# Attention's three input products in split fp32r passes, both low parts on GpSimd, and a new order on all engines

## Chip, cores and metric

One core of a Trainium2 chip runs the whole program. The time is device microseconds of that core for one execution; smaller is better. The median of three runs of the kernel before is 3992.88 us (3990.99 to 3996.99).

## What is computed

Four layers run in sequence on a tensor of 16 sequences of 512 tokens with 128 channels: a retention layer, a mixture of experts, a linear-attention layer of eight blocks, and a local-attention layer. Only the third is touched. Each of its eight blocks does this (shortened):

```python
q, k, v = x @ Wq + bq, x @ Wk + bk, x @ Wv + bv      # 128 -> 128 each
Q, K = elu(q) + 1, elu(k) + 1
KV, Ksum = sum(K * v, tokens), sum(K, tokens)
V = Q * KV / (Q * Ksum + EPS_Z)
x = layernorm(gelu(V @ Wo + bo) + x) * ln1_s + ln1_b
h = gelu(x @ Wf1 + bf1)                               # 128 -> 512
x = layernorm(gelu(h @ Wf2 + bf2) + x) * ln2_s + ln2_b
```

All of it is in fp32.

## The kernel before

`l1_attention` keeps all 16 sequences in SBUF as `xw` (channels on partitions, 512 tokens along the row). One **step** handles one sequence at eight different stages at once: sequence `at` has its key, query and value products made, `at-1` its elementwise work on keys and queries, `at-3` its output product, `at-4` its first layer norm, `at-5` the wide product with `Wf1`, `at-6` the product with `Wf2` and its residual, `at-7` its second norm. There are 16 steps a block and 8 blocks, 128 in all, with no drain between blocks: of each block's 16 steps nine (sequences 7 to 15) run in a loop on every engine (`Fori(HEAD, B)`), seven (0 to 6) stand as straight code, and an outer loop goes over the blocks.

Nothing schedules this: each engine runs its instructions in the order in which `step` writes them, and semaphores say when one may start. An engine that waits holds up all that stands behind it in its own order. These are the pieces that the prediction speaks of (lines of the kernel before):

- TensorE: 16 pieces a step. Eight are fp32 products of 128x128 by 128x512 (each shows as two MATMUL instructions): four of `second_product` (L270), one with `Wo` (L306), and key, query and value (L293, L295, L328). Four are `first_product(f)` with `Wf1`, made by `split_matmul` in three fp32r passes (L44 to L46): weight high by data low, weight low by data high, high by high. Four groups of four 128x128 transposes (L255) bring data to token rows and back: of `y1` (into bank T1), of `xn1`, of `y2` (into bank T2), of `xn2`.
- VectorE: `layer_stats` (L70, L75) reads the transposed bank; `norm` (L416) normalises it, for the second norm ("norm2") and the first ("norm1"); L436 makes the attention value `qv`; L445 makes K ("kk"), from two SBUF tensors; L451 to L454 small coefficients ("va"); L458 ("e") one 512-wide operation on `ex` in place; L461 and L470 the products with K and with Q; L467 writes the scaled first norm to `xw`; L476 casts it to fp32r (`x1_hi`), and L424 subtracts that from it (`x1_lo`) at the head of the next step.
- ScalarE: a table load (L347), two exponentials, two Relus, a logarithm and another exponential, a second table load (L372), and the Gelus: `ffo` (L386), four `hid` (L380), `att` (L398), and L393, which writes `xw`.
- GpSimd: for each of the two norms a small `a_ve` and a power `a_rstd` on 128x4 (L498, L500), and the two residual additions on 128x512, `y2` (L511, after `ffo`) and `y1` (L515, after `att`).
- SyncE's queue: the next block's weights, each load behind a wait for the last reader of the old ones.

In the rows of the profile buffer numbers and part prefixes are left out, so that `x1_hi` and `x_hi` both read `a_x_hi`, and `y1` and `y2` both read `a_y`.

Of the kernel before, what the change touches and what calls it, by code (L numbers as in the profile page):

```python
# [78 lines left out]
def l1_attention(nc, ctx, g, w):  # L79
# [130 lines left out]
    def _(sp):  # L210
# [23 lines left out]
        with sp.Fori(0, A_BLOCKS - 1) as b:  # L234
            sp.wait_ge(w_f1_split, b + 1)
            load_f1(b + 1)
            sp.wait_ge(v_mm, done(b * B + (B - 1)))
# [4 lines left out]
            load_f(b + 1)

    @block.tensor
    def _(pe):
# [12 lines left out]
        def step(blk, n):  # L258
# [48 lines left out]
            if there[5]:  # L307
                first_product(2)
            if there[4]:
                pe.wait_ge(xn1_done, done(at - 4))  # L310
                transposes(T1, [xn1[:, c, :] for c in range(C)], u1_mm)
            if there[5]:
                first_product(3)
            if there[6]:
                pe.wait_ge(y2_done, done(at - 6))
                pe.wait_ge(x_done, at + (B - 6))
                transposes(T2, [y2[:, c * P:(c + 1) * P] for c in range(C)], t2_mm)
# [1933 lines left out]
```

## Time and profile before

| | us |
|---|---|
| median of 3 runs | 3992.88 |
| profiled execution, its own time | 3994.43 |
| span of the profiled execution | 3992.6 |
| of it, the layer touched (856 to 2383 us) | 1527 |
| TensorE busy in the layer | 1485.43 |
| ScalarE busy in the layer | 1398.72 |
| VectorE busy in the layer | 1371.48 |
| GpSimd busy in the layer | 747.89 |

The mean granted clock of TensorE over the span is 0.95, and 0.99 in the layer. An engine's busy time adds up the stretches in which at least one of its instructions ran; an instruction that stands blocked after its start counts as busy too. The start of one instruction to the start of the next behind it on the same engine is the time for which it really held its engine, since ends overlap with the next start.

### The profile page before, as it was taken

How to read it: one execution, taken by the hardware profiler on the slowest of the kernel's cores; microseconds unless marked ns; L12 is line 12 of the kernel's file. 1: busy time of each engine (PE TensorE's matmuls, PEld its weight loads, DVE VectorE, ACT ScalarE, POOL GpSimd, SP SyncE). 2: the span in 40 equal slices, each digit the busy share in tenths (PEclk: the TensorE clock that was granted, in tenths of full speed). 3: DMA queues.
4: the chain of work that ended last, by engine and by line, in shares of the span. 5: the costliest groups of instructions: out<-in, count | busy, mean ns of one | idle time of the engine just before them, and what ended most of it. 6: DMA issues, size and time to landing. Idle time of an engine off the chain costs nothing. (4 is left out here: it accounts for less than half of the span.)

```text
span 3992.6 us, 94580 instructions
## 1 busy us (share of the span) xinstructions
PE 3526.3 (88%) x25712; PEld 2417.4 (61%) x25713; DVE 3201.2 (80%) x10898; ACT 3005.0 (75%) x6251; POOL 1800.6 (45%) x2013
## 2 busy tenths in 40 slices
PE   7999609539999999999999986999998989999987
PEld 5777509415555555555555554777775567777754
DVE  6888505449989999898999976988896788988876
ACT  2333405459999999999999966999996489999934
POOL 2222260444544555454545545555552155555512
PEclk9999859769999999999999998999998999999988
DMA  1000122110000000000000000000000000000001
GB/s 32 11 11 10 50 95 63 49 32 0 9 0 9 2 7 2 7 2 7 3 6 3 3 1 24 0 0 0 0 0 12 2 5 0 0 0 0 0 0 43
DMA packets 62083, 49.57 MB, mean 12 GB/s; under 512 B 8749, under 2 KB 54770, under 8 KB 61810
## 3 DMA queue, kind: packets, MB, share of 16 engines
q1 hardware_dynamic: 57842, 39.70, 3.2%
q0 software_dynamic: 4096, 8.40, 0.7%
q14 instruction: 110, 0.90, 0.1%
q8 instruction: 35, 0.57, 0.1%
HBM read 30.24 MB, written 17.83 MB: 12 GB/s over the span
## 5 line engine op out<-in xcount | busy, mean ns | idle before, releaser
L270 PE MATMUL bank<-a_hid,a_w_f 128*128 128x512 f32 x1024 | 524.8, 595 | 0.0
L923 ACT ACTIVATE l_pb<-l_sm,l_nmx,l_rs 128x128 f32<-128x128 f32 x1024 | 495.7, 499 | 0.0
L380 ACT ACTIVATE a_hid<-bank,a_cols 128x512 f32<-128x512 f32 x512 | 348.1, 687 | 74.1 <-PE bank L46 70.7
L416 DVE TENSOR_SCALAR a_xn<-bank,a_mv,a_rstd 128x128 f32<-128x128 f32 x1024 | 347.9, 402 | 15.8 <-POOL a_rstd L500 6.5
L44 PE MATMUL bank<-a_x_lo,a_w_f_hi 128*128 128x512 f32 x512 | 341.7, 667 | 18.2 <-DVE a_x_lo L424 14.8
L500 POOL TENSOR_TENSOR a_rstd<-a_ve,a_mhalf 128x4 f32<-128x4 f32 x256 | 321.3, 1255 | 21.3
L498 POOL TENSOR_SCALAR a_ve<-a_mv 128x4 f32<-128x4 f32 x256 | 73.0, 285 | 438.1 <-DVE a_mv L75 438.1
L1025 DVE CUSTOM_DVE_ANT_0 l_sm<-bank,l_band 128x128 f32<-128x128 f32 x1024 | 234.2, 284 | 22.5 <-PE bank L796 21.2
L511 POOL TENSOR_TENSOR a_y<-a_ffo,xw_all 128x512 f32<-128x512 f32 x128 | 188.8, 1475 | 138.4 <-ACT a_ffo L386 138.3
L515 POOL TENSOR_TENSOR a_y<-a_att,xw_all 128x512 f32<-128x512 f32 x128 | 164.9, 1289 | 183.8 <-ACT a_att L398 183.8
L1016 DVE TENSOR_TENSOR l_ra<-bank,l_tab 128x512 f32<-128x512 f32 x256 | 175.5, 685 | 84.0 <-ACT l_sq L944 81.1
L70 DVE BATCH_NORM_STATS2 a_st<-bank 128x6 f32<-128x128 f32 x1024 | 226.5, 283 | 17.1 <-PE bank L255 17.0
L270 PEld LDWEIGHTS bank<-a_hid,a_w_f 128*128 128x128 f32 x1024 | 175.3, 191 | 74.1 <-issue 62.7
L1176 POOL TENSOR_TENSOR l_rs<-l_ss,l_mhalf 128x8 f32<-128x8 f32 x128 | 213.4, 1667 | 10.6
L1174 POOL TENSOR_SCALAR l_ss<-l_ss 128x16 f32<-128x16 f32 x128 | 34.0, 265 | 405.2 <-DVE l_ss L1066 405.2
L1166 POOL TENSOR_TENSOR l_rs<-l_ss,l_mhalf 128x8 f32<-128x8 f32 x128 | 210.3, 1643 | 0.0
L44 PE MATMUL bank<-l_w_qkv_lo,l_hs_hi 128*128 128x512 f32 x384 | 190.9, 497 | 21.4 <-POOL l_hs_lo L1154 21.0
L923 ACT ACTIVATION_READ_ACCUMULATOR l_pb<-l_sm,l_nmx,l_rs 128x1 f32 x1024 | 207.6, 203 | 0.0
L806 PE MATMUL bank<-l_vw,l_pt 128*64 128x64 f32 x2048 | 170.3, 226 | 39.1 <-ACT l_pt L949 37.2
L45 PE MATMUL bank<-a_x_hi,a_w_f_lo 128*128 128x512 f32 x512 | 202.6, 396 | 0.0
L46 PE MATMUL bank<-a_x_hi,a_w_f_hi 128*128 128x512 f32 x512 | 202.4, 395 | 0.0
L806 PEld LDWEIGHTS bank<-l_vw,l_pt 128*64 128x64 f32 x2048 | 138.4, 137 | 86.0 <-issue 86.0
(288 smaller groups left out, 11205.9 us busy)
## 6 DMA issues: line engine op xcount, KB each, us to landing
x_sorted<-nr_zeros SPq DMA_DIRECT2D x8, 576.0 KB, 6.6
ex_xin<-x_sorted SPq DMA_DIRECT2D x72, 64.0 KB, 1.8
y_sorted<-ex_yo SPq DMA_DIRECT2D x72, 64.0 KB, 1.6
l_xt<-in_L_attn_hidden_states SPq DMA_DIRECT2D x64, 64.0 KB, 1.8
a_w_f<-in_L_attn_Wf SPq DMA_DIRECT2D x16, 256.0 KB, 2.8
out_x<-n_xn SPq DMA_DIRECT2D x16, 256.0 KB, 2.3
ex_w<-in_L_ffn_W SPq DMA_DIRECT2D x8, 256.0 KB, 4.5
l_w_qkv<-in_L_ffn_wqkv SPq DMA_DIRECT2D x2, 768.0 KB, 4.6
```

What stands on the lines that cost most here:

```text
L44: pe.matmul(out, lhs[0], rhs[1], start=True, stop=False)
L45: pe.matmul(out, lhs[1], rhs[0], start=False, stop=False)
L70: last = dve.bn_stats(stats[:, c, :], x[:, c, :])
L270: return pe.matmul(bank[:, F, :], w_f2[:, f, :], hid[:, f, :], start=(f == 0), stop=(f == FT - 1))
L380: act.activation(hid[:, f, :], bank[:, H + f % 2, :], ACT.Gelu_apprx_tanh, bias=col_f1(b, f)).then_inc(h_done, 1)
L416: last = dve.tensor_scalar(dst[:, c, :], tiles(src)[:, c, :], mv[:, i, c, 0:1], rstd[:, i, c:c + 1], ALU.subtract, ALU.mult)
L500: pool.tensor_tensor(rstd[:, i, :], ve[:, i, :], mhalf[:, :], ALU.pow).then_inc(rs_s, 1)
L806: mm = pe.matmul(bank[v * L_WIN:(v + 1) * L_WIN, O, h], pt[:, half, k, v * L_WIN:(v + 1) * L_WIN], values_of[:, cc, h], start=True, stop=True)
L923: a = act.activation(pb[:, c % 2, h, :], sm[:, h, :], ACT.Exp, bias=nmx[:, h:h + 1], scale=rs[:, cc, h:h + 1], accum_out=psum[:, c % 2, h: ...
L1025: x = dve.tensor_tensor_reduce(sm[:, h, :], bank[:, S0 + r, k * P:(k + 1) * P], allowed, 1.0, MASKED * 2, ALU.add, ALU.max, mx[:, h:h + 1])
L1166: pool.tensor_tensor(rs[:, c1, 0:L_HEADS], ss[:, 0:L_HEADS], mhalf[:, 0:L_HEADS], ALU.pow).then_inc(rs_done, 1)
L1176: pool.tensor_tensor(rs[:, c, L_HEADS:], ss[:, L_HEADS:], mhalf[:, 0:L_HEADS], ALU.pow).then_inc(rsk_done, 1)
```

## The change

The products with Wq, Wk and Wv become split products like those with Wf1. For that, new buffers and semaphores: `w_qkv_hi`, `w_qkv_lo` and, for the data of the current sequence, `x_hi`, `x_lo` (one buffer each).

- VectorE casts `xw` of sequence `at` to `x_hi` near the head of its step, and at a block's first step casts the 128x384 weights to `w_qkv_hi` and subtracts to `w_qkv_lo`.
- GpSimd makes both low parts, `x1_lo` (moved from VectorE, now first in its step) and `x_lo` (between its two norms' powers).
- TensorE: the value product goes to the head of the next step, `first_product(1)` ahead of the key product, `first_product(3)` ahead of the transposes of `xn1`, the transposes of `y2` behind `second_product(0)`, the query product to the end of the step. The key product waits for `x_split` in place of `x_done`.
- ScalarE: Relu of the key first, then the logarithm, the key's exponential, the exponential of `zz`, the query's exponential and Relu.
- VectorE: the small coefficients move to the head of the step; kk and e now stand ahead of norm1; the product with Q stands ahead of the write of `xw`.
- SyncE's queue: the load of the next Wq, Wk, Wv goes ahead of that of Wf1 and waits for the weights' split in place of the block's last value product.

The core of the diff:

```diff
+    w_qkv_hi, w_qkv_lo = sb("w_qkv_hi", [P, 3, D], F32R), sb("w_qkv_lo", [P, 3, D], F32R)
+    x_hi, x_lo = sb("x_hi", [P, T], F32R), sb("x_lo", [P, T], F32R)
...
         with sp.Fori(0, A_BLOCKS - 1) as b:
+            sp.wait_ge(w_qkv_split, b + 1)
+            load_a(b + 1)
             sp.wait_ge(w_f1_split, b + 1)
             load_f1(b + 1)
-            sp.wait_ge(v_mm, done(b * B + (B - 1)))
-            load_a(b + 1)
...
+            def input_product(bk, i):
+                return split_matmul(pe, bank[:, bk, :], (w_qkv_hi[:, i, :], w_qkv_lo[:, i, :]), (x_hi[:, :], x_lo[:, :]))
+
+            if there[1]:
+                pe.wait_ge(kv_done, done(at - 2))
+                input_product(VB, 2).then_inc(v_mm, 1)
...
+                pe.wait_ge(x_split, done(at))
                 pe.wait_ge(ek_done, done(at - 1))
-                pe.matmul(bank[:, KB, :], w_qkv[:, 1, :], x, start=True, stop=True).then_inc(k_mm, 1)
-                pe.wait_ge(eq_done, done(at - 1))
-                pe.matmul(bank[:, QB, :], w_qkv[:, 0, :], x, start=True, stop=True).then_inc(q_mm, 1)
-            if there[5]:
-                first_product(1)
+                input_product(KB, 1).then_inc(k_mm, 1)
...
             if there[0]:
-                pe.wait_ge(kv_done, done(at - 1))
-                pe.matmul(bank[:, VB, :], w_qkv[:, 2, :], x, start=True, stop=True).then_inc(v_mm, 1)
+                pe.wait_ge(eq_done, done(at - 1))
+                input_product(QB, 0).then_inc(q_mm, 1)
...
-            if there[5]:
-                dve.wait_ge(x1_hi_done, done(at - 5))
-                dve.tensor_tensor(x1_lo[:, :], xw[:, seq(n, 5), :], x1_hi[:, :].bitcast(F32), ALU.subtract).then_inc(x1_split, 1)
...
+            if there[0]:
+                dve.wait_ge(x_done, at + 1)
+                dve.wait_ge(v_mm, done(at - 1))
+                apart(dve, g)
+                dve.tensor_copy(x_hi[:, :], xw[:, seq(n, 0), :]).then_inc(x_hi_done, 1)
+                if isinstance(n, int) and n == 0:
+
+                    dve.wait_ge(wa_in, (blk + 1) * 48)
+                    dve.tensor_copy(w_qkv_hi[:, :, :], w_qkv[:, :, :]).then_inc(w_qkv_hi_done, 1)
+                    dve.wait_ge(w_qkv_hi_done, blk + 1)
+                    dve.tensor_tensor(w_qkv_lo[:, :, :], w_qkv[:, :, :], w_qkv_hi[:, :, :].bitcast(F32), ALU.subtract).then_inc(w_qkv_split, 1)
...
         def step(blk, n):
             at = blk * B + n
+            if has(blk, n, 5):
+                pool.wait_ge(x1_hi_done, done(at - 5))
+                pool.tensor_tensor(x1_lo[:, :], xw[:, seq(n, 5), :], x1_hi[:, :].bitcast(F32), ALU.subtract).then_inc(x1_split, 1)
             if has(blk, n, 7):
                 rs(1, mv2_done, ve2_done, rs2_done, done(at - 7))
+            if has(blk, n, 0):
+                pool.wait_ge(x_hi_done, done(at))
+                pool.tensor_tensor(x_lo[:, :], xw[:, seq(n, 0), :], x_hi[:, :].bitcast(F32), ALU.subtract).then_inc(x_split, 1)
             if has(blk, n, 4):
                 rs(0, mv1_done, ve1_done, rs1_done, done(at - 4))
```

Where the order moves, three places count. First VectorE in the middle of the looped step, from the value `qv` (L436, after the change L460) to the product with K (L461, then L476). Before:

```order
L436 TENSOR_SCALAR a_qv<-a_zz,a_nva,a_va 128x512
L416 TENSOR_SCALAR a_xn<-bank,a_mv,a_rstd 128x128 [waits a1_u1_mm,a1_rs1_done]
L416 TENSOR_SCALAR a_xn<-bank,a_mv,a_rstd 128x128 x3
L443 REGISTER_ALU
L444 REGISTER_ALU [waits a1_ek_done]
L445 ISA [waits a1_kv_done]
L445 SCALAR_TENSOR_TENSOR a_kk,a_ksum<-a_ex,a_re 128x512
L451 ISA [waits a1_coef]
L451 RECIPROCAL a_rks<-a_rks 128x1
```

There norm1 (L416) stands ahead of kk (L445), and the coefficients behind it. The same stretch of VectorE after the change:

```order
L460 TENSOR_SCALAR a_qv<-a_zz,a_nva,a_va 128x512
L465 ISA [waits a1_kv_done,a1_ek_done]
L465 SCALAR_TENSOR_TENSOR a_kk,a_ksum<-a_ex,a_re 128x512
L468 TENSOR_SCALAR a_ex<-a_ex 128x512 [waits a1_eq_done]
L471 REGISTER_ALU [waits a1_rs1_done]
L423 TENSOR_SCALAR a_xn<-bank,a_mv,a_rstd 128x128 [waits a1_u1_mm]
L423 TENSOR_SCALAR a_xn<-bank,a_mv,a_rstd 128x128 x3
L476 ISA [waits a1_v_mm,a1_k_done]
L476 SCALAR_TENSOR_TENSOR a_junk,a_kvsum<-bank,a_cols,a_kk 128x512
```

kk and e now stand ahead of norm1 (L416, then L423), the coefficients are gone from here. Second, GpSimd's whole looped step before:

```order
L498 TENSOR_SCALAR a_ve<-a_mv 128x4 [waits a1_mv2_done]
L500 TENSOR_TENSOR a_rstd<-a_ve,a_mhalf 128x4 [waits a1_ve2_done]
L496 REGISTER_ALU
L498 TENSOR_SCALAR a_ve<-a_mv 128x4 [waits a1_mv1_done]
L500 TENSOR_TENSOR a_rstd<-a_ve,a_mhalf 128x4 [waits a1_ve1_done]
L509 REGISTER_ALU
L511 ISA [waits a1_t2_mm,a1_ff_done]
L511 TENSOR_TENSOR a_y<-a_ffo,xw_all 128x512
```

Only the two small pairs stand ahead of `y2` (L511) there. GpSimd's looped step up to the wait for the same addition (L530) after the change:

```order
L519 TENSOR_TENSOR a_x_lo<-xw_all,a_x_hi 128x512
L509 REGISTER_ALU
L511 TENSOR_SCALAR a_ve<-a_mv 128x4 [waits a1_mv2_done]
L513 TENSOR_TENSOR a_rstd<-a_ve,a_mhalf 128x4 [waits a1_ve2_done]
L523 REGISTER_ALU
L524 ISA [waits a1_x_hi_done]
L524 TENSOR_TENSOR a_x_lo<-xw_all,a_x_hi 128x512
L509 REGISTER_ALU
L511 TENSOR_SCALAR a_ve<-a_mv 128x4 [waits a1_mv1_done]
L513 TENSOR_TENSOR a_rstd<-a_ve,a_mhalf 128x4 [waits a1_ve1_done]
L528 REGISTER_ALU
L530 ISA [waits a1_t2_mm,a1_ff_done]
```

Two 128x512 subtractions now stand in the queue ahead of `y2`. Third, the end of TensorE's looped step before, from the transposes of `xn1` on:

```order
L255 MATMUL bank<-ident_sb,a_xn 128x128 [waits a1_xn1_done]
L255 MATMUL bank<-ident_sb,a_xn 128x128 x3
L264 REGISTER_ALU
L44 MATMUL bank<-a_x_lo,a_w_f_hi 128x512 [waits a1_h_done]
L45 MATMUL bank<-a_x_hi,a_w_f_lo 128x512
L46 MATMUL bank<-a_x_hi,a_w_f_hi 128x512
L316 REGISTER_ALU [waits a1_y2_done]
L255 MATMUL bank<-ident_sb,a_y 128x128 [waits a1_x_done]
L255 MATMUL bank<-ident_sb,a_y 128x128 x3
L270 MATMUL bank<-a_hid,a_w_f 128x512 [waits a1_h_done,a1_att_done]
L328 MATMUL bank<-xw_all,a_w_qkv 128x512 [waits a1_kv_done]
```

A split product, the transposes of `y2` and two fp32 products follow there. The end of TensorE's looped step after the change, from the same transposes on:

```order
L259 MATMUL bank<-ident_sb,a_xn 128x128 [waits a1_xn1_done]
L259 MATMUL bank<-ident_sb,a_xn 128x128 x3
L274 MATMUL bank<-a_hid,a_w_f 128x512 [waits a1_h_done,a1_att_done]
L259 MATMUL bank<-ident_sb,a_y 128x128 [waits a1_x_done,a1_y2_done]
L259 MATMUL bank<-ident_sb,a_y 128x128 x3
L44 MATMUL bank<-a_x_lo,a_w_qkv_hi 128x512 [waits a1_eq_done]
L45 MATMUL bank<-a_x_hi,a_w_qkv_lo 128x512
L46 MATMUL bank<-a_x_hi,a_w_qkv_hi 128x512
```

The fourth split product is now ahead of these transposes, and a split query product ends the step where an fp32 value product did.

## Rows read from the trace of the kernel before

**Rows 1.** Busy time by stretch, the layer: PE, PEld, DVE, ACT, POOL, then clock and DMA.

```profile
856.00:2383.00 1527.00, 1485.43 (x5633) 874.89 (x5633) 1371.48 (x4884) 1398.72 (x1922) 747.89 (x768) 0.99 0.02 5
```

**Rows 2.** Timeline, TensorE in looped steps: start, length, engine, line.

```profile
1500.96 0.40 PE L46 MATMUL bank<-a_x_hi,a_w_f_hi 128*128 128x512 f32 x1
1501.19 1.02 PE L270 MATMUL bank<-a_hid,a_w_f 128*128 128x512 f32 x2
1502.05 1.02 PE L293 MATMUL bank<-xw_all,a_w_qkv 128*128 x2
...
1504.46 0.60 PE L255 MATMUL bank<-ident_sb,a_xn 128*128 128x128 f32 x4
1504.90 1.02 PE L306 MATMUL bank<-a_qv,a_w_o 128*128 x2
...
1516.31 1.02 PE L306 MATMUL bank<-a_qv,a_w_o 128*128 x2
...
1528.01 1.02 PE L306 MATMUL bank<-a_qv,a_w_o 128*128 x2
```

**Rows 3.** Timeline, VectorE in one looped step.

```profile
1499.57 0.69 DVE L424 TENSOR_TENSOR a_x_lo<-xw_all,a_x_hi 128x512 fp32r<-128x512 f32 x1 [0.41 <-issue]
1500.18 0.88 DVE L70 BATCH_NORM_STATS2 a_st<-bank 128x6 f32<-128x128 f32 x4
...
1501.51 1.35 DVE L416 TENSOR_SCALAR a_xn<-bank,a_mv,a_rstd 128x128 f32<-128x128 f32 x4
1502.77 0.54 DVE L436 TENSOR_SCALAR a_qv<-a_zz,a_nva,a_va 128x512 f32 x1
...
1504.67 1.33 DVE L445 SCALAR_TENSOR_TENSOR a_kk<-a_ex,a_re 128x512 f32<-128x512 f32 x1
...
1506.42 0.42 DVE L458 TENSOR_SCALAR a_ex<-a_ex 128x512 f32<-128x512 f32 x1
1506.75 0.74 DVE L461 SCALAR_TENSOR_TENSOR a_junk<-bank,a_cols,a_kk 128x512 f32<-128x512 f32 x1
...
1510.95 0.69 DVE L424 TENSOR_TENSOR a_x_lo<-xw_all,a_x_hi 128x512 fp32r<-128x512 f32 x1 [0.40 <-issue]
```

**Rows 4.** Timeline, a straight step: TensorE behind the transposes of y1, VectorE's first read.

```profile
1274.27 1.02 PE L270 MATMUL bank<-a_hid,a_w_f 128*128 128x512 f32 x2
...
1274.47 0.89 DVE L70 BATCH_NORM_STATS2 a_st<-bank 128x6 f32<-128x128 f32 x4 [0.29 <-PE bank L255]
```

**Rows 5.** Timeline, the same straight step: VectorE and GpSimd on SBUF.

```profile
1278.96 0.68 DVE L445 SCALAR_TENSOR_TENSOR a_kk<-a_ex,a_re 128x512 f32<-128x512 f32 x1
1279.02 1.75 POOL L511 TENSOR_TENSOR a_y<-a_ffo,xw_all 128x512 f32<-128x512 f32 x1 [1.39 <-ACT a_ffo L386]
...
1279.76 1.04 DVE L453 TENSOR_TENSOR a_va<-a_kvsum,a_rks 128x1 f32<-128x1 f32 x1
```

**Rows 6.** By line, over all steps: count, shortest, median and longest in ns.

```profile
L453 DVE TENSOR_TENSOR a_va<-a_kvsum,a_rks x128: 158/160/1210, 872.7 to 2342.7; - x72, 128x1 f32<-128x1 f32 x56
```

**Rows 7.** By line: the cast x1_hi on VectorE.

```profile
L476 DVE CAST a_x_hi<-xw_all x128: 411/418/657, 892.1 to 2362.0; 128x512 fp32r x72, 128x512 fp32r<-128x512 f32 x56
```

**Rows 8.** Timeline, ScalarE and the GpSimd addition y2 in looped steps.

```profile
1496.96 1.28 ACT L347 ACT_TABLE_LOAD   x1
...
1503.31 0.69 ACT L386 ACTIVATE a_ffo<-bank,a_cols 128x512 f32<-128x512 f32 x1
...
1504.18 1.27 POOL L511 TENSOR_TENSOR a_y<-a_ffo,xw_all 128x512 f32<-128x512 f32 x1 [0.83 <-ACT a_ffo L386]
...
1507.36 0.39 PE L46 MATMUL bank<-a_x_hi,a_w_f_hi 128*128 128x512 f32 x1
...
1507.98 0.69 ACT L380 ACTIVATE a_hid<-bank,a_cols 128x512 f32<-128x512 f32 x1 [0.43 <-PE bank L46]
```

**Rows 9.** By line: GpSimd's subtraction with an fp32r result in the last layer.

```profile
L1154 POOL TENSOR_TENSOR l_hs_lo<-l_y,l_hs_hi x128: 455/460/466, 2448.0 to 3763.3; 128x128 fp32r<-128x128 f32 x128
```

**Rows 10.** By line: the subtraction in VectorE's split of the Wf1 weights.

```profile
L482 DVE TENSOR_TENSOR a_w_f_lo<-a_w_f,a_w_f_hi x8: 691/692/693, 892.8 to 2198.8; 128x512 fp32r<-128x512 f32 x8
```

More of the change, by code:

```diff
@@ L311, in step @@
                 transposes(T1, [xn1[:, c, :] for c in range(C)], u1_mm)
-            if there[5]:
[L313 to L317, printed above, removed]
             if there[5]:
@@ L325, in step @@
                 second_product(0, at - 5)
+            if there[6]:
+                pe.wait_ge(y2_done, done(at - 6))
+                pe.wait_ge(x_done, at + (B - 6))
+                transposes(T2, [y2[:, c * P:(c + 1) * P] for c in range(C)], t2_mm)
             if there[0]:
-                pe.wait_ge(kv_done, done(at - 1))
-                pe.matmul(bank[:, VB, :], w_qkv[:, 2, :], x, start=True, stop=True).then_inc(v_mm, 1)
+                pe.wait_ge(eq_done, done(at - 1))
+                input_product(QB, 0).then_inc(q_mm, 1)
         block_loop(pe, step)
@@ L361, in step @@
             if there[1]:
[L362 to L366 removed]
+                act.activation(ex[:, 1, :], bank[:, KB, :], ACT.Exp, bias=col("bk", b)).then_inc(ek_done, 1)
             if there[3]:
@@ L370, in step @@
                 act.activation(zz[:, :], zz[:, :], ACT.Exp, bias=ln_eps_z, scale=-1.0).then_inc(z_done, 1)
+            if there[1]:
+                act.wait_ge(q_mm, done(at - 1))
+                act.wait_ge(q_done, done(at - 2))
+                apart(act, g)
+                act.activation(ex[:, 0, :], bank[:, QB, :], ACT.Exp, bias=col("bq", b))
+                act.activation(re[:, 0, :], bank[:, QB, :], ACT.Relu, bias=col("bq", b)).then_inc(eq_done, 1)
             if exps and (not isinstance(blk, int) or blk or n > 2):
@@ L436, in step @@
                 dve.tensor_scalar(qv[:, seq(n, 3), :], zz[:, :], nva[:, old], va[:, old], ALU.mult, ALU.add).then_inc(v_done, 1)
-            if there[4]:
-                dve.wait_ge(rs1_done, done(at - 4))
-                dve.wait_ge(u1_mm, done(at - 5))
-                norm(T1, xn1, 0, xn1_done)
             if there[1]:
@@ L446, in step @@
                                          op0=ALU.min, op1=ALU.add, accum_out=ksum[:, one]).then_inc(k_done, 1)
-            if there[2]:
-                j, two = at - 2, bass.ds(seq(n, 2), 1)
-                dve.wait_ge(coef, done(j))
-                apart(dve, g)
-                dve.reciprocal(rks[:, two], rks[:, two]).then_inc(rec, 1)
-                dve.wait_ge(rec, done(j))
-                dve.tensor_tensor(va[:, two], kvsum[:, two], rks[:, two], ALU.mult)
-                dve.scalar_tensor_tensor(out=nva[:, two], in0=kvsum[:, two], scalar=-1.0,
-                                         in1=rks[:, two], op0=ALU.mult, op1=ALU.mult).then_inc(va_done, 1)
-            if there[1]:
                 dve.wait_ge(eq_done, done(at - 1))
                 dve.tensor_scalar(ex[:, 0, :], ex[:, 0, :], 1.0, -1.0, ALU.min, ALU.add).then_inc(e_done, 1)
+            if there[4]:
+                dve.wait_ge(rs1_done, done(at - 4))
+                dve.wait_ge(u1_mm, done(at - 5))
+                norm(T1, xn1, 0, xn1_done)
+            if there[1]:
                 dve.wait_ge(k_done, done(at - 1))
@@ L463, in step @@
                 dve.tensor_scalar(rks[:, one], ksum[:, one], TINY, None, ALU.max).then_inc(coef, 1)
+                dve.wait_ge(e_done, done(at - 1))
+                dve.scalar_tensor_tensor(out=qv[:, seq(n, 1), :], in0=ex[:, 0, :], scalar=1.0, in1=re[:, 0, :],
+                                         op0=ALU.add, op1=ALU.add).then_inc(q_done, 1)
             if there[4]:
@@ L490, in _ @@
     def _(pool):
-        for s in (y1_done, y2_done, ve1_done, ve2_done, rs1_done, rs2_done):
+        for s in (y1_done, y2_done, ve1_done, ve2_done, rs1_done, rs2_done, x1_split, x_split):
             pool.sem_inc(s, BEGIN)
```

34 lines of the change are left out of this document (17 added, 17 removed).

## The prediction, made before the changed kernel ran

> **What bounds the kernel now.** I read the busy times of the layer first. The change touches nothing outside its 1527 us, and within it TensorE is busy for 97%, ScalarE for 92%, VectorE for 90%, GpSimd for 49%, at a clock of 0.99 [rows 1]. Three engines are nearly full, so shares don't name the bound; the timeline of one step does. On TensorE I take start-to-start times: an fp32 product holds it for 0.86 us (1501.19 to 1502.05), one fp32r pass for 0.23 (1500.96 to 1501.19), so a split product for 0.69 to 0.70, and four transposes for 0.44 (1504.46 to 1504.90) [rows 2]. A step has eight fp32 products, four split ones and four transpose groups: 6.88 + 2.80 + 1.76 = 11.44, and the step from one output product to the next takes 11.41 [rows 2]. TensorE is therefore the bound there. But the next looped step takes 11.70 (1516.31 to 1528.01), and the looped steps alternate so: 11.56 on average. In them VectorE is the bound: its step is 11.38 (1499.57 to 1510.95), of which 0.65 is kk stretched from 0.68 to 1.33, and 0.40 is idle at the loop's edge [rows 3, 5]. When kk is stretched more, TensorE waits. So 56 straight steps are bound by TensorE at 11.41, and 72 looped ones by both.
>
> What stretches kk is the third thing to see. In the straight step kk starts at 1278.96, `y2` on GpSimd at 1279.02; `y2` then takes 1.75 rather than 1.27, and va, next on VectorE with two SBUF inputs, takes 1.04 rather than 0.16, ending with `y2` [rows 5, 6, 8]. The two engines exclude each other: the one that comes second stands still. From kk's end at 1279.64 to va's free start (1280.80 less 0.16) `y2` held the way for 1.0 us.
>
> **The change, part by part.** *TensorE*: three products at 0.86 become three at 0.70, 0.48 less; the new sum is 5 x 0.86 + 7 x 0.70 + 1.76 = 10.96. The value product at the head of the next step only moves.
>
> *VectorE*: `x1_lo` leaves (0.61, 1499.57 to 1500.18), a cast comes (0.33, as e of the same size and length, 1506.42 to 1506.75) [rows 3, 7]. Without blocking the looped step was 11.38 - 0.65 = 10.73 and becomes 10.45; a straight one, without the edge, 10.05.
>
> *GpSimd*: two subtractions of 128x512. The 128x128 one with an fp32r result takes 0.46 [rows 9]; `y2` of the same size as ours takes 1.27 [rows 8], and I take that. GpSimd's 748 us are 5.8 a step, and become 8.4 of 11, so it is no bound by work. Each subtraction could block VectorE for 1.0, or nothing. I price both at nothing: `x1_lo` starts when the cast x1_hi is done, while VectorE reads statistics from PSUM, and `x_lo` starts behind the power of norm2, while VectorE is in statistics and norm2, all of it from PSUM; norms on PSUM are the cover, and it costs 1.0 a step each if that cover is gone.
>
> *The order.* kk and e now stand ahead of norm1, and TensorE needs norm1 for its transposes of `xn1`. Set zero at the end of the transposes of `y1`. VectorE starts its statistics 0.20 later [rows 4]; then 1.33 to norm2, 1.26 to `qv`, about 0.5 to kk [rows 3], so kk runs from 3.29 and e may start at 3.89 to 3.97. `y2` needs `ffo`, which needs `second_product(3)`: on TensorE 0.86 + 0.70 + 0.86 = 2.42, then 0.39 to ScalarE (from the end of a pass's slot at 1507.59 to 1507.98), 0.69 for `ffo` and 0.18 to GpSimd (1504.00 to 1504.18) [rows 2, 8]. So `y2` comes at 3.67, in the middle of kk, and is queued when e comes. I take it that the one queued first goes first, as in the row where `y2` went ahead of va. Then e waits for 1.0, and norm1 with it: 0.20 + 1.33 + 1.26 + 0.5 + 0.68 + 1.0 + 0.33 + 1.37 + 0.15 = 6.82 until TensorE's transposes of `xn1`, and from their start to zero of the next step 0.44 + 0.86 + 0.44 + 0.70 + 0.70 + 0.86 + 0.44 = 4.44. The step is 11.26. VectorE alone in a looped step needs 10.45 + 1.0 = 11.45, which is later: these 72 steps fall from 11.56 to 11.45 only.
>
> If ScalarE were late, `y2` would come behind e and nothing would block. From the start of the last `hid` to the next `ffo` it needs 0.70 + 6.35 = 7.05 (1496.96 to 1503.31 for the second term; the new order has the same operations) [rows 8]. In a step of 10.96 `hid` starts at 6.52 + 0.39 = 6.91, so `ffo` at 13.96 - 10.96 = 3.00 and `y2` at 3.87, against e at 3.89 to 3.97: a tie. In a step of 11.4 ScalarE has time to spare, `y2` is at 3.67, and the blocking keeps itself up. So I let half of the straight steps escape: their mean is (11.26 + 10.96) / 2 = 11.11. The looped ones, entered behind a block's edge where VectorE is late, stay at 11.45.
>
> The Trainium skill's page "SBUF — State Buffer", section "Who interferes with whom", says that VectorE and GpSimd share one pair of SBUF ports as an exclusive lock, taken by operations with two SBUF inputs and by fast single-input casts and scalar operations alike, and that issue order decides who blocks. The trace agrees for two inputs (va, 0.16 to 1.04); of casts it shows one in 128 at 0.66 rather than 0.42 [rows 6, 7]. By that rule e blocks, and the sum is the one above; were e free of the lock, the first rival's.
>
> *Weights and queues.* At a block's first step VectorE splits 128x384: three quarters of the cast's 0.42 and of the subtraction's 0.69 plus a wait, about 0.9 [rows 7, 10]; where VectorE has time to spare some of it hides. I take 0.7 x 8 = 5.6, and 1.0 for the first block's fill. The loads moved ahead on SyncE's queue have a whole block of 16 steps: nothing. The new wait of the key product for `x_split` holds up all of TensorE behind it. Its turn comes at 0.86 + 0.70 + 0.86 + 0.70 = 3.12; `x_lo` starts behind norm2's power, which norm2 itself wants at 1.53, and takes 1.27, so it is done by 2.80: nothing, and one for one what it is later than 3.12 if not.
>
> **Sum** against the profiled execution's 3994.43: looped 72 x (11.56 - 11.45) = 7.9, straight 56 x (11.41 - 11.11) = 16.8, less 6.6: 18 faster, 3976.3. That execution lies 1.55 above the median, so **3975**.
>
> **Rivals.** *First, e is not held up* (VectorE, which follows kk at once, goes ahead of the queued `y2`, or e doesn't stand in GpSimd's way at all). Then TensorE is the bound everywhere at 10.96: 56 x 0.45 + 72 x 0.60 = 68.4, less 6.6, gives 3932.6, on the median 3931. For it: the tie above, and no row that shows GpSimd getting in between two operations of VectorE that follow at once. Against it: va's row.
>
> *Second, the gain is eaten*: all straight steps block (11.26), the looped ones at 11.50, the weights' split costs its full 0.9: 8.4 + 4.3 - 8.2 = 4.5 faster, 3988.
>
> *Third, slower*: `y1` is under way when VectorE comes to its product with Q, now ahead of the write of `xw`. Unblocked, that product comes at about 6.4 and `y1` (output product at 5.12, then 0.39, 0.69, 0.18) at 6.4; blocked by `y2`, it comes at 7.4, when `y1` is just through. Each tenth by which the longer queue on GpSimd makes `y1` later adds a tenth; from 0.1 on, VectorE's looped step passes today's 11.56. At 0.33 it is 11.78: 72 x 0.22 = 16, straight steps as today, and 6.6: 4017 profiled, 4015.
>
> **How the numbers follow.** Forecast 3975, own range 3962 to 3987: 0.40. First rival 0.30 (3922 to 3950), second 0.14, third 0.16. Differences under 0.2% (8 us) a measurement of this kernel can't tell from none. Faster by more takes the first rival and 0.34 of the forecast: 0.64; within 0.2% the second and the rest of the forecast, 0.20; slower 0.16. For 8 in 10 the range runs from inside the first rival to the near part of the third: 3924 to 4005.
>
> **What would show it.** Right: e mostly near 1.4 us and `y2` near 1.7 in looped steps, TensorE waiting at the transposes of `xn1` for norm1, steps of 11.45 looped. First rival: e at 0.42 throughout, no wait on norm1, steps of 10.96. Third: the product with Q at over 1 us. TensorE's 10.96 would be wrong if the passes with Wq, Wk, Wv start more than 0.23 apart; the subtractions' price, if GpSimd's take much more than 1.27 or va and kk stretch under them.

## The result and the profile after

The changed kernel takes 4048.86 us (median of 4, 4045.70 to 4052.46) against 3993.59: 1.0139 times as long, interval 1.0123 to 1.0155. It is 55 us slower; 3975 was forecast. The profiled execution took 4048.17, 53.7 more than the one before, and the layer accounts for all of it: from its first to its last instruction 1582 us instead of 1527.

The busy times of the layer by stretch (PE, PEld, DVE, ACT, POOL, clock, DMA; [rows 1] before):

```profile
857.00:2439.00 1582.00, 1474.38 (x6017) 941.94 (x6017) 1372.72 (x4900) 1404.09 (x1922) 1070.50 (x1024) 0.98 0.02 4
```

TensorE has a little less to do, in a longer time: 93% busy rather than 97%. VectorE's busy time is the same as before although `x1_lo` left it; GpSimd's grew by 323. Shares tell no more than that. The timeline of VectorE, in one looped step (answers to [rows 3]):

```profile
1514.54 0.16 DVE L433 RECIPROCAL a_rks<-a_rks  x1 [0.53 <-issue]
...
1515.35 0.43 DVE L442 CAST a_x_hi<-xw_all 128x512 fp32r x1 [0.24 <-issue]
...
1518.29 0.54 DVE L460 TENSOR_SCALAR a_qv<-a_zz,a_nva,a_va 128x512 f32 x1
1518.74 0.69 DVE L465 SCALAR_TENSOR_TENSOR a_kk<-a_ex,a_re 128x512 f32<-128x512 f32 x1
...
1519.35 1.50 DVE L468 TENSOR_SCALAR a_ex<-a_ex 128x512 f32<-128x512 f32 x1
1520.77 1.35 DVE L423 TENSOR_SCALAR a_xn<-bank,a_mv,a_rstd 128x128 f32<-128x128 f32 x4
...
1522.78 0.67 DVE L480 SCALAR_TENSOR_TENSOR a_qv<-a_ex,a_re 128x512 f32 x1
1523.38 0.80 DVE L485 TENSOR_SCALAR xw_all<-bank,a_cols 128x512 f32 x1
1524.44 0.43 DVE L489 CAST a_x_hi<-xw_all 128x512 fp32r x1 [0.27 <-DVE xw_all L485]
...
1526.71 0.16 DVE L433 RECIPROCAL a_rks<-a_rks  x1 [0.52 <-issue]
```

VectorE has no gap longer than 0.53 in it: its own step is 1526.71 - 1514.54 = 12.17, and nothing outside it is waited for. e takes 1.50. GpSimd and TensorE in the same step (answers to [rows 2, 8]):

```profile
1517.63 1.23 POOL L513 TENSOR_TENSOR a_rstd<-a_ve,a_mhalf 128x4 f32<-128x4 f32 x1
1518.63 1.93 POOL L530 TENSOR_TENSOR a_y<-a_ffo,xw_all 128x512 f32<-128x512 f32 x1
1521.31 1.27 POOL L534 TENSOR_TENSOR a_y<-a_att,xw_all 128x512 f32<-128x512 f32 x1 [0.75 <-ACT a_att L405]
```

```profile
1519.07 1.12 PE L313 MATMUL bank<-a_qv,a_w_o 128*128 x2
...
1522.18 0.66 PE L259 MATMUL bank<-ident_sb,a_xn 128*128 128x128 f32 x4 [0.60 <-DVE a_xn L423]
...
1531.25 1.12 PE L313 MATMUL bank<-a_qv,a_w_o 128*128 x2
```

`y2`'s row begins at 1518.63; kk, from 1518.74, still runs at its free length, and then e, which follows kk at once, stands until `y2` is through. norm1 comes 1.09 late (e's 1.42 to the next start, less 0.33), and TensorE waits for it. From one output product to the next: 12.18. A straight step runs otherwise (answers to [rows 5]):

```profile
1261.70 0.54 DVE L460 TENSOR_SCALAR a_qv<-a_zz,a_nva,a_va 128x512 f32<-128x512 f32 x1
1262.15 0.69 DVE L465 SCALAR_TENSOR_TENSOR a_kk<-a_ex,a_re 128x512 f32<-128x512 f32 x1
...
1262.77 0.42 DVE L468 TENSOR_SCALAR a_ex<-a_ex 128x512 f32<-128x512 f32 x1
1263.78 1.37 DVE L423 TENSOR_SCALAR a_xn<-bank,a_mv,a_rstd 128x128 f32<-128x128 f32 x4 [0.59 <-POOL a_rstd L513]
```

```profile
1261.75 1.99 POOL L513 TENSOR_TENSOR a_rstd<-a_ve,a_mhalf 128x4 f32<-128x4 f32 x1
1263.71 1.31 POOL L530 TENSOR_TENSOR a_y<-a_ffo,xw_all 128x512 f32<-128x512 f32 x1
```

Here the power for norm1 starts 0.05 behind `qv`, takes 1.99 rather than 1.23, and keeps `y2` back until e is done; norm1 waits 0.59 for it. In the looped step the power starts 0.66 ahead of `qv`. The difference, 0.71, is near the 0.77 that VectorE idles at a loop's head (0.53 + 0.24; nothing in straight steps); that the one makes the other is not shown. Further on in the same straight step `y1`, which follows the late `y2` at once, stands in the way of the product with Q, 1.02 instead of 0.67:

```profile
1264.97 1.29 POOL L534 TENSOR_TENSOR a_y<-a_att,xw_all 128x512 f32<-128x512 f32 x1
...
1265.79 1.02 DVE L480 SCALAR_TENSOR_TENSOR a_qv<-a_ex,a_re 128x512 f32<-128x512 f32 x1
```

All steps, from one output product to the next, over blocks 2 to 7 by their place in the block (medians; for looped steps the mean):

| step | before | after |
|---|---|---|
| looped, 9 a block, mean | 11.54 | 12.20 |
| straight, from the output product in the step of sequence 0, 1, 2, 3, 5 | 11.41 each | 11.95, 11.16, 11.15, 11.03, 11.27 |
| straight, sequence 4, with the split of Wf1 | 11.84 | 12.94 |
| into the loop | 14.70 | 14.59 |
| block | 187.4 | 193.9 |

Looped steps lose 5.9 a block, the Wf1 step 1.1, the first 0.54; the other straight ones gain 1.0. The Wf1 step's loss has a row of its own, by line, where [rows 10] had 692 ns:

```profile
L495 DVE TENSOR_TENSOR a_w_f_lo<-a_w_f,a_w_f_hi 128x512 fp32r<-128x512 f32 x8 | 13.2, 1648 | 0.3
```

VectorE's cast `x_hi` behind it comes late, `x_lo` after it, and TensorE's key product waits for `x_lo` in that step:

```profile
1285.63 0.50 PE L44 MATMUL bank<-a_x_lo,a_w_qkv_hi 128*128 128x512 f32 x1 [1.19 <-POOL a_x_lo L524]
```

In a block's first step the split of Wq, Wk and Wv holds VectorE for 0.86. Behind it e stands for 1.49, as in looped steps, and TensorE waits for norm1:

```profile
1229.04 1.49 DVE L468 TENSOR_SCALAR a_ex<-a_ex 128x512 f32<-128x512 f32 x1
...
1231.86 0.66 PE L259 MATMUL bank<-ident_sb,a_xn 128*128 128x128 f32 x4 [0.71 <-DVE a_xn L423]
```

### The profile page after: what moved, and what is told of

It is laid out like the page before. It is cut to its first block and busy times, and to the rows that moved or that the text cites. A ratio compares the mean times of both kernels' runs of the same rounds, so it can differ in the third digit from the quotient of the medians.

```text
span 4046.4 us, 96185 instructions
## 1 busy us (share of the span) xinstructions
PE 3514.1 (87%) x26096; PEld 2483.0 (61%) x26097; DVE 3202.3 (79%) x10914; ACT 3008.6 (74%) x6251; POOL 2121.2 (52%) x2269
## 5 line engine op out<-in xcount | busy, mean ns | idle before, releaser
L423 DVE TENSOR_SCALAR a_xn<-bank,a_mv,a_rstd 128x128 f32<-128x128 f32 x1024 | 346.4, 399 | 24.9 <-POOL a_rstd L513 24.7
L44 PE MATMUL bank<-a_x_lo,a_w_f_hi 128*128 128x512 f32 x512 | 356.8, 697 | 1.9 <-DVE a_w_f_lo L495 1.9
L387 ACT ACTIVATE a_hid<-bank,a_cols 128x512 f32<-128x512 f32 x512 | 335.8, 686 | 5.0 <-issue 2.1
L519 POOL TENSOR_TENSOR a_x_lo<-xw_all,a_x_hi 128x512 fp32r<-128x512 f32 x128 | 164.4, 1284 | 299.2 <-DVE a_x_hi L489 299.2
L259 PE MATMUL bank<-ident_sb,a_xn 128*128 128x128 f32 x1024 | 166.7, 286 | 60.7 <-DVE a_xn L423 57.7
L530 POOL TENSOR_TENSOR a_y<-a_ffo,xw_all 128x512 f32<-128x512 f32 x128 | 216.0, 1688 | 2.2 <-ACT a_ffo L393 2.1
L259 PEld LDWEIGHTS bank<-ident_sb,a_y 128*128 128x128 f32 x1024 | 127.8, 141 | 136.6 <-issue 135.9
L259 PEld LDWEIGHTS bank<-ident_sb,a_xn 128*128 128x128 f32 x1024 | 113.4, 142 | 149.3 <-DVE a_xn L423 142.1
```

Source lines behind the costliest of these rows:

```text
L44: pe.matmul(out, lhs[0], rhs[1], start=True, stop=False)
L259: mm = pe.transpose(tiles(b)[:, c, :], src[c], ident[:, :])
L387: act.activation(hid[:, f, :], bank[:, H + f % 2, :], ACT.Gelu_apprx_tanh, bias=col_f1(b, f)).then_inc(h_done, 1)
L423: last = dve.tensor_scalar(dst[:, c, :], tiles(src)[:, c, :], mv[:, i, c, 0:1], rstd[:, i, c:c + 1], ALU.subtract, ALU.mult)
L530: pool.tensor_tensor(y2[:, :], ffo[:, :], xw[:, seq(n, 6), :], ALU.add).then_inc(y2_done, 1)
```

## The experiments

The port theory says that VectorE sets the looped step, and that what it loses is one of its SBUF operations standing behind an addition on GpSimd. Its rivals put the loss on GpSimd's longer queue, on TensorE, or on the loop's head. "Looped" below is the usual looped step, "straight" the usual straight one, in us from one output product to the next; ratios are to the kernel before.

**e behind norm1.**

```diff
-                dve.tensor_scalar(ex[:, 0, :], ex[:, 0, :], 1.0, -1.0, ALU.min, ALU.add).then_inc(e_done, 1)
             if there[4]:
...
                 norm(T1, xn1, 0, xn1_done)
             if there[1]:
...
+                dve.tensor_scalar(ex[:, 0, :], ex[:, 0, :], 1.0, -1.0, ALU.min, ALU.add).then_inc(e_done, 1)
```

> One edit to the changed kernel: VectorE's e moves from ahead of norm1 to right behind it. Port theory (VectorE sets the looped step of 12.13 us, and 1.09 of it is e standing blocked while y2 on GpSimd holds SBUF): y2 now runs beside norm1, which reads PSUM; e is back at 0.42 from 1.50, the looped step falls to about 11.04, near TensorE's 10.96, and the whole by 72 x 1.09 = 78 us, to about 3970. Queue theory (GpSimd's longer queue, power, x_lo, power, y2, makes everything behind it late, e's length is only a symptom): the looped step stays at 12.0 or over, and the time at 4045 or over.

Measured: 4052.75, 1.0147 (1.0130 to 1.0163); looped 11.81, straight 12.1. e is free in looped steps, as the port theory says, and the time does not fall, as it does not say. The timeline, VectorE and GpSimd in a looped step:

```profile
1525.41 0.42 DVE L473 TENSOR_SCALAR a_ex<-a_ex 128x512 f32<-128x512 f32 x1
...
1526.48 1.43 DVE L480 SCALAR_TENSOR_TENSOR a_qv<-a_ex,a_re 128x512 f32 x1
```

```profile
1526.09 1.27 POOL L534 TENSOR_TENSOR a_y<-a_att,xw_all 128x512 f32<-128x512 f32 x1 [0.74 <-ACT a_att L405]
```

The product with Q now stands behind `y1`, for 0.75: the collision moved on. In straight steps e itself stands behind `y1` (1.47).

**Coefficients behind norm1**, off the loop's head.

```diff
-            if there[2]:
-                j, two = at - 2, bass.ds(seq(n, 2), 1)
...
                 norm(T1, xn1, 0, xn1_done)
+            if there[2]:
+                j, two = at - 2, bass.ds(seq(n, 2), 1)
```

> One edit to the changed kernel: the three small coefficient operations go back from the head of VectorE's step to behind norm1. Tipping theory (in looped steps VectorE idles 0.52 + 0.24 us at the head, so that kk comes 0.1 us behind y2's start; in straight steps it idles 0 there, kk and e come while the power still runs, and e is free): the head loses some 0.8 us, kk and e come before y2, e is at 0.42, the power on GpSimd at 2.0 instead of 1.2, norm1 waits up to 0.6 for it, and the looped step falls to 11.0 to 11.4, the time by 50 to 80 us. If only the shorter idle time counts and e stays blocked: 12.13 - 0.36 = 11.77, 26 us less. Queue theory: 12.1 still.

Measured: 4068.83, 1.0193 (1.0176 to 1.0210); looped 12.20, straight 11.5. The tipping guess missed: VectorE still idles 0.62 at the loop's head, the power still starts 0.35 ahead of `qv` (1523.37 to 1523.72), e is at 1.49, and in straight steps va itself stands behind an addition (825 ns on the mean, 160 free).

**`y2` for 64 of 512 columns**, the rest left out as zeros.

```diff
+        pool.memset(y2[:, :], 0.0)
...
-                pool.tensor_tensor(y2[:, :], ffo[:, :], xw[:, seq(n, 6), :], ALU.add).then_inc(y2_done, 1)
+                pool.tensor_tensor(y2[:, 0:64], ffo[:, 0:64], xw[:, seq(n, 6), 0:64], ALU.add).then_inc(y2_done, 1)
```

> The changed kernel with y2 made for 64 of its 512 columns only, the rest left out (zeros): the same place in GpSimd's queue, an eighth of the work. Port theory: what e waits for is y2's hold on SBUF, so e falls from 1.50 to at most 0.6 and the looped step from 12.13 to about 11.1. Queue theory: e and the step depend on what stands ahead of y2, and both stay (1.4 and 12.1).

Measured: one time, 4018.41; looped 11.81. VectorE's two operations in a looped step:

```profile
1520.21 0.54 DVE L468 TENSOR_SCALAR a_ex<-a_ex 128x512 f32<-128x512 f32 x1
...
1522.68 1.31 DVE L480 SCALAR_TENSOR_TENSOR a_qv<-a_ex,a_re 128x512 f32 x1
```

e's length is `y2`'s work: 1.50 becomes 0.54. As above, the product with Q meets `y1` in its place. A block's first step takes 11.00 instead of 11.95, with the split of Wq, Wk and Wv still in it.

**Input products in fp32 again.**

```diff
-                return split_matmul(pe, bank[:, bk, :], (w_qkv_hi[:, i, :], w_qkv_lo[:, i, :]), (x_hi[:, :], x_lo[:, :]))
+                return pe.matmul(bank[:, bk, :], w_qkv_hi[:, i, :].bitcast(F32), xw[:, seq(n, 1 if i == 2 else 0), :], start=True, stop=True)
```

> The changed kernel with the three products with Wq, Wk, Wv in fp32 again, in the new places (they use the high part of the weights alone, which leaves out the low part); both low parts, all casts and all orders stay. TensorE's own sum goes back from 10.96 to 11.44. VectorE-bound theory: looped steps don't notice (12.1 to 12.2), straight steps go from 11.1 to about 11.4, so some 56 x 0.35 = 20 us more, about 4068. TensorE theory (the split products are what the step gains or loses by): every step grows by 0.48, 61 us more, about 4110.

Measured: 4062.81, 1.0173 (1.0156 to 1.0190); looped 12.13, straight 11.4 to 11.6. Looped steps don't notice 0.48 more on TensorE, so TensorE doesn't set them.

**Both low parts for 64 columns in looped steps.**

```diff
+            W = T if isinstance(n, int) else 64
...
-                pool.tensor_tensor(x_lo[:, :], xw[:, seq(n, 0), :], x_hi[:, :].bitcast(F32), ALU.subtract).then_inc(x_split, 1)
+                pool.tensor_tensor(x_lo[:, 0:W], xw[:, seq(n, 0), 0:W], x_hi[:, 0:W].bitcast(F32), ALU.subtract).then_inc(x_split, 1)
```

> The changed kernel with both low parts made for 64 of 512 columns in looped steps (the rest is left as it was, which leaves out work): GpSimd loses some 2 us a looped step. Port theory: y2 comes when ffo is there, as before, and e still stands behind it: e 1.3 to 1.5, looped steps 12.0 to 12.15. Load theory: the two subtractions are what costs, looped steps fall to 11.5 or less.

Measured: one time, 4052.01; looped 12.13, e 1.51. In this order GpSimd's load as such costs nothing in these steps.

**VectorE's old order** (norm1, kk, coefficients, e, product with K, xw, product with Q, x1_hi), everything else as changed.

```diff
...
-                dve.reciprocal(rks[:, two], rks[:, two]).then_inc(rec, 1)
...
+                norm(T1, xn1, 0, xn1_done)
             if there[1]:
...
+                dve.reciprocal(rks[:, two], rks[:, two]).then_inc(rec, 1)
...
-                norm(T1, xn1, 0, xn1_done)
```

> The changed kernel with VectorE's order of the kernel before (norm1, kk, coefficients, e, product with K, write of xw, product with Q, x1_hi); split products, both low parts on GpSimd and all other orders stay. Order theory (the split and GpSimd's load are harmless, VectorE's new order is what costs: e and the Q product meet y2 and y1): e at 0.42 and the Q product at 0.68 in looped steps, kk stretched at most to 1.33 as before; looped steps 11.0 to 11.4, the time 3950 to 3985. Load theory (GpSimd's two more subtractions make some pair collide in any order): looped steps 11.7 or over, the time 4010 or over.

Measured: 4013.78, 1.0056 (1.0039 to 1.0073). Looped steps run at 10.92, TensorE's sum, in blocks 2 to 7 (11.95 in the first, 11.8 to 12.1 in the last); straight ones at 11.85. VectorE and GpSimd in a straight step:

```profile
1267.64 1.36 DVE L423 TENSOR_SCALAR a_xn<-bank,a_mv,a_rstd 128x128 f32<-128x128 f32 x4 [1.19 <-POOL a_rstd L516]
...
1269.73 1.02 DVE L468 TENSOR_TENSOR a_va<-a_kvsum,a_rks 128x1 f32<-128x1 f32 x1
```

```profile
1264.56 1.29 POOL L527 TENSOR_TENSOR a_x_lo<-xw_all,a_x_hi 128x512 fp32r<-128x512 f32 x1
...
1269.07 1.67 POOL L537 TENSOR_TENSOR a_y<-a_att,xw_all 128x512 f32<-128x512 f32 x1 [0.20 <-ACT a_att L405]
```

There norm1 waits 1.19 for its power, which stands behind `x_lo` in GpSimd's queue, and va 0.86 for `y1`. So the queue does count, in straight steps.

**e behind norm1, and xw ahead of the product with Q.**

```diff
+                dve.tensor_scalar(xw[:, k, :], bank[:, T1, :], col("ln1_s", b), col("ln1_b", b), ALU.mult, ALU.add).then_inc(x1_done, 1)
...
                 dve.scalar_tensor_tensor(out=qv[:, seq(n, 1), :], in0=ex[:, 0, :], scalar=1.0, in1=re[:, 0, :],
...
-                dve.tensor_scalar(xw[:, k, :], bank[:, T1, :], col("ln1_s", b), col("ln1_b", b), ALU.mult, ALU.add).then_inc(x1_done, 1)
```

> The changed kernel with e behind norm1 and the write of xw ahead of the product with Q, so that this product comes 0.75 later, when y1 is nearly through, and x1_hi no longer follows its input directly (0.27 of wait less). Port theory: in looped steps the Q product waits some 0.2 instead of 0.75, the step falls from 11.81 (e behind norm1 alone) to about 11.0; straight steps, where e meets y1, only lose the 0.27 and stay near 11.9; the time about 3990. Load theory: looped steps 11.7 or over, 4040.

Measured: 3991.92, 0.9997 (0.9987 to 1.0006); looped 11.35, straight 10.92 (11.75 behind the Wf1 step). In looped steps nothing collides any more; xw waits 0.54 for TensorE's transposes. x1_hi starts without idle time: the wait of 0.27 is gone. Most straight steps, which were to stay at 11.9, came out free.

**All PSUM reads next to each other** (kk, norm1, product with K, xw, then e, product with Q, x1_hi).

```diff
-                dve.tensor_scalar(ex[:, 0, :], ex[:, 0, :], 1.0, -1.0, ALU.min, ALU.add).then_inc(e_done, 1)
...
                 dve.tensor_scalar(xw[:, k, :], bank[:, T1, :], col("ln1_s", b), col("ln1_b", b), ALU.mult, ALU.add).then_inc(x1_done, 1)
+                dve.tensor_scalar(ex[:, 0, :], ex[:, 0, :], 1.0, -1.0, ALU.min, ALU.add).then_inc(e_done, 1)
```

> The changed kernel with everything of VectorE that reads PSUM put next to each other behind kk (norm1, product with K, write of xw, 2.7 us), and e and the product with Q behind them, ahead of x1_hi: y2 and y1 (2.55 us together) then have PSUM work beside them. Port theory: e at 0.42, Q product at 0.68 in looped and straight steps, xw waits some 0.25 for TensorE's transposes, looped steps near 11.05, straight ones near 11.2 (norm1 waits for the power), the time about 3960. Load theory: 11.7 or over, 4030.

Measured: 4024.48, 1.0083 (1.0066 to 1.0099); looped 11.92, straight 10.9 to 11.3. No collision in looped steps, but xw waits 0.89 for the transposes of `xn1`, which e no longer fills. A wait took the collision's place.

**The better order for each kind of step**, without and with the split of Wf1 ahead of x1_hi; and that split alone in the changed kernel.

```diff
+            if straight:
+                keys()
+                norm1()
+            else:
+                norm1()
+                keys()
+                coefficients()
```

```diff
+                dve.tensor_tensor(w_f1_lo[:, :], w_f1[:, :], w_f1_hi[:, :].bitcast(F32), ALU.subtract).then_inc(w_f1_split, 1)
                 dve.tensor_copy(x1_hi[:, :], xw[:, k, :]).then_inc(x1_hi_done, 1)
...
-                dve.tensor_tensor(w_f1_lo[:, :], w_f1[:, :], w_f1_hi[:, :].bitcast(F32), ALU.subtract).then_inc(w_f1_split, 1)
```

> The changed kernel with one order of VectorE in looped steps and another in straight ones: looped as in the kernel before (norm1, kk, coefficients, e), straight with the coefficients at the head and kk, norm1, e; in both the write of xw ahead of the product with Q. Port theory (the loss is nothing but which of VectorE's SBUF operations meets y2 or y1, and a loop's head shifts that by some 0.7 us): looped steps 10.92, as in the run with the old order, straight steps 10.92, as in the run with e behind norm1 and xw ahead, the block's total near 181 us against 187.4 before, the time near 3945. Rival (each order leaves the step to the next in a state in which the other's pair collides): looped steps 11.3 to 12.2, the time 3985 or over.

> The same as by_kind, and the split of the Wf1 weights ahead of the cast x1_hi, so that x1_lo on GpSimd isn't yet under way when VectorE subtracts. Port theory: that subtraction falls from 1.65 to 0.69, the step that holds it loses up to 0.96, in eight blocks 5 to 8 us more than by_kind gains. Rival (that step waits for something else): nothing.

> One edit to the changed kernel: the split of the Wf1 weights stands ahead of the cast x1_hi. Port theory: the subtraction w_f1_lo falls from 1.65 to 0.69, the step that holds it from 12.94 to about 12.0, the time by some 8 us to 4041; looped steps stay at 12.13. Rival: TensorE was late there for the new split's low part x_lo, and nothing changes.

Measured: by_kind 4002.56 (3979.76 to 4016.91), 1.0015 (0.9996 to 1.0033); by_kind_split_first 3976.91 (3969.16 to 3990.19), 0.9960 (0.9948 to 0.9973), the fastest of all, ahead of both kernels; split_first 4044.27, 1.0126 (1.0109 to 1.0142), which in the whole is not clear of the changed kernel's 1.0139. The Wf1 step falls by 1.06 (12.94 to 11.89) with `w_f1_lo` at 693 ns, and TensorE no longer waits for `x_lo` in it: that term is `x1_lo`'s collision. The 3945 expected of by_kind was missed, as it is two programs in one: in blocks 4 to 6 its looped steps take 10.92, in the first three and the seventh 11.95 (in the last 11.8 to 12.1). Three steps on VectorE, then the same three on GpSimd: two of a block at 11.95 (its second looped step and a later one), then one of a block at 10.92:

```profile
1130.91 0.16 DVE L439 TENSOR_TENSOR a_va<-a_kvsum,a_rks  x1
...
1166.77 1.26 DVE L439 TENSOR_TENSOR a_va<-a_kvsum,a_rks  x1
...
1727.45 0.16 DVE L439 TENSOR_TENSOR a_va<-a_kvsum,a_rks  x1
```

```profile
1130.92 1.29 POOL L553 TENSOR_TENSOR a_y<-a_att,xw_all 128x512 f32<-128x512 f32 x1 [1.08 <-ACT a_att L405]
...
1166.74 1.28 POOL L553 TENSOR_TENSOR a_y<-a_att,xw_all 128x512 f32<-128x512 f32 x1 [1.04 <-ACT a_att L405]
...
1727.69 1.49 POOL L553 TENSOR_TENSOR a_y<-a_att,xw_all 128x512 f32<-128x512 f32 x1 [1.22 <-ACT a_att L405]
```

A product of 128 numbers, va, that starts 0.03 behind `y1` costs 1.1 in that step; 0.01 ahead of `y1` it was still free. It costs as much in each looped step that follows, 0.02 to 0.05 behind `y1` every time, while in the blocks at 10.92 it stays 0.21 to 0.26 ahead: each step starts as the one before did. So by_kind's time goes by how many of its blocks fall on which side. In by_kind_split_first one block, the fifth, went over from 10.92 to 11.94 in mid-loop.

**No collision anywhere**: norm1, kk, product with K, xw, e, coefficients, product with Q, in all steps or in looped ones only.

```diff
+            norm1()
+            keys()
...
+            halves()
+            coefficients()
```

> The changed kernel with the split of the Wf1 weights ahead of x1_hi and one order of VectorE in all steps: norm1, kk, product with K, write of xw, e, coefficients, product with Q, x1_hi, so that y2 has norm1 beside it and y1 the two operations behind kk, all on PSUM. Port theory: no level of 11.95 in any block, looped steps 10.92 to 11.0; straight steps near 11.0 (11.85 with the old order, of which 0.86 was the coefficient product behind y1); e, va and the Q product at their free lengths; the time 3935 to 3955. Rival (GpSimd's load makes norm1 wait for its power in every order, 1.19 in straight steps): straight steps stay over 11.7, the time 3975 or over.

> As by_kind_split_first, with the looped steps alone in the order of all_covered; straight steps with the coefficients at the head and kk, norm1, e. Port theory: the level of 11.95 is gone from all blocks, looped steps 10.92 to 11.0 and runs of the same program agree again, straight steps 10.92 (the two last of a block up to 11.75); the time near 3945. Rival (a late entry into the loop alone makes the slow level): some blocks at 11.9, the time 3970 or over and a wide spread.

Measured: 4005.74, 1.0032 (1.0020 to 1.0044), and 4001.68, 1.0023 (1.0014 to 1.0032); 3935 to 3955 was expected. The level of 11.95 is gone from all blocks, and so is 10.92: looped steps take 11.65. VectorE in one of them, all_covered:

```profile
1177.65 1.37 DVE L423 TENSOR_SCALAR a_xn<-bank,a_mv,a_rstd 128x128 f32<-128x128 f32 x4 [0.33 <-POOL a_rstd L531]
...
1179.81 0.75 DVE L489 SCALAR_TENSOR_TENSOR a_junk<-bank,a_cols,a_kk 128x512 f32<-128x512 f32 x1 [0.18 <-DVE a_kk L453]
...
1180.91 0.81 DVE L495 TENSOR_SCALAR xw_all<-bank,a_cols 128x512 f32 x1 [0.28 <-issue]
```

Waits of 0.18 (in every other block) and 0.28 came with the order, beside 0.33 for the power.

**e back between kk and the product with K, coefficients behind xw** (shown against by_kind_y1_covered); then the same with fp32 products.

```diff
             else:
                 norm1()
                 keys()
+                halves()
...
-                halves()
                 coefficients()
```

> As by_kind_split_first, but in looped steps the three coefficient operations stand behind the write of xw, where y1 is through: norm1, kk, e, product with K, write of xw, coefficients, product with Q, x1_hi. Port theory, with VectorE nearly full: va no longer stands behind y1, no block at 11.95, and e between kk and the product with K hides the waits of 0.18 and 0.31 of the order before; looped steps 10.92 to 11.1 in all blocks, the time 3940 to 3955, ahead of both kernels. Rival (the loop's entry decides a slow level whatever the order; or GpSimd's queue does): looped steps 11.6 or over in some blocks, the time 3970 or over.

> by_kind_coef_late with the products with Wq, Wk, Wv in fp32 again (the high part of the weights alone, which leaves out the low part). If VectorE is out of the way there, TensorE's sum decides, and each of its 128 steps grows by the three products' 0.48: steps of 11.41, some 55 us more than by_kind_coef_late. If VectorE still decides (11.65 as in the run before), nothing in looped steps and 25 us from straight ones.

Measured: 3992.93, 0.9998 (0.9989 to 1.0007), where 3940 to 3955 was expected; looped 11.31 in blocks 2 to 7 but 12.2 in the last; with fp32 products 4008.03, 1.0040 (1.0025 to 1.0055), looped 11.39, straight 11.41. The wait of 0.18 is gone, those of 0.24 ahead of xw and 0.33 for the power stay. The split products are worth 0.08 in such looped steps, and 0.48 in straight ones. In the last block e comes 0.05 behind `y1` and stands:

```profile
2242.92 1.50 DVE L459 TENSOR_SCALAR a_ex<-a_ex 128x512 f32<-128x512 f32 x1
```

```profile
2242.87 1.27 POOL L560 TENSOR_TENSOR a_y<-a_att,xw_all 128x512 f32<-128x512 f32 x1 [0.72 <-ACT a_att L405]
```

In the blocks before it e starts some 0.26 ahead of `y1` (1721.90 to 1722.16) and takes 0.42.

## Why the prediction was wrong

**TensorE's new sum of 10.96 was right**: 10.92 in every version and stretch where nothing holds it up, 11.41 with fp32 products.

**e in `y2`'s way for 1.0 a looped step was right**: 1.09, e at 1.50, `y2` at 1.93, TensorE waiting at the transposes of `xn1`. That `y2` is the cause is shown by the run with 64 columns. The Trainium skill's page "SBUF — State Buffer", section "Who interferes with whom", lists `tensor_scalar` among the operations that can take the ports shared with GpSimd; the trace agrees, as e, a `tensor_scalar` with a single SBUF input, went from 0.42 to 1.50. One detail differed: `y2`'s row begins 0.11 ahead of kk's and not in its middle, and kk was not held up all the same. The power ahead of `y2` on GpSimd ends at 1518.86, behind kk's start, so the start of `y2`'s row doesn't say who goes first.

**VectorE's unblocked looped step of 10.45 is the step of the sum that failed.** It is 12.13 - 1.09 = 11.04. The working priced the moved operations and the reordering by their own lengths. Three waits came with them: 0.24 idle between the coefficients and the cast at the loop's head, where the change put both; 0.12 more at the edge itself (0.52 for 0.40); and 0.27 because x1_hi now directly follows the write of `xw` that it reads, where the product with Q stood between. They add up to 0.63, where 0.59 was missing (0.63 in the step of 12.17 shown). Two other runs give the same unblocked step: 11.81 less the 0.75 that the product with Q stood is 11.06 with e behind norm1, and 11.81 less 0.63 and 0.12 is 11.06 with `y2` narrow. That each of the three waits counts in full is read from the rows; only that of 0.27 went in a run, with other moves. All 72 looped steps together took 45 us more than before, where 8 less was forecast: 53 of the 72 us by which the profiled execution missed, some 42 of them from the 0.59.

**GpSimd's subtractions at nothing was wrong in one step a block and right in looped ones.** The cover named for `x1_lo`, statistics on PSUM, is not what follows x1_hi in the step that splits Wf1: there another SBUF subtraction follows, and it stood for 0.96. The key product's wait for `x_split`, also at nothing, then came to 1.19 in that step. It came out 1.4 above the forecast's (11.84 - 0.30), 11 us in all. In straight steps `x_lo` makes the power late, and norm1 waits 0.59, which the working didn't hold; the steps' 11.03 to 11.27 are near its 11.11 all the same. That is luck: the working's mean was of steps at 11.26 and 10.96, and the places where e is free (sequences 2, 3 and 5) take 11.03 to 11.27 themselves.

**Half of the straight steps escape**: e was free in 34 of 56, by the mechanism of the tie, though what held `y2` back was the power, not ScalarE.

**The weights' split** at 0.7 a block cannot be read from a block's first step. That is 0.54 above the old one (11.95 against 11.41), but the split's 0.86 on VectorE lies ahead of that stretch, and what is lost there is e behind `y2`: with `y2` narrow the same step takes 11.00. The stretch in which the split lies, from the output product of sequence 15 to that of 0, takes 12.19, where the looped steps ahead of it take 12.14. So 11.95 is near the forecast's 11.81 for another reason. The first block's fill, set at 1.0, cost 6.5: its first output product stands at 885.3 instead of 878.8, of which 0.8 lies ahead of the layer. TensorE waits there for `w_qkv_lo`, and then three times for `x_lo` (2.34, 2.33 and 1.96):

```profile
866.89 0.77 PE L44 MATMUL bank<-a_x_lo,a_w_qkv_hi 128*128 128x512 f32 x1 [4.14 <-DVE a_w_qkv_lo L448]
...
873.41 0.51 PE L44 MATMUL bank<-a_x_lo,a_w_qkv_hi 128*128 128x512 f32 x1 [2.34 <-POOL a_x_lo L524]
```

**The rivals.** The third had the sign, and a time (4015) still 34 short of the measured one. Its mechanism did not act in the usual looped step, where the product with Q was at 0.67. It did act elsewhere: that product took 0.99 to 1.54 in 32 of 56 straight steps, and 1.31 to 1.43 in the first looped step of five of the eight blocks. It acts in the usual looped step as soon as e is out of the way (1.43). The first, TensorE at 10.96 everywhere, was reached in looped steps by one order and in straight steps by another, by none in both throughout.
